# q and k taken out of PSUM by ScalarE in two passes, the moves of the softmax sums issued by SyncE, and several steps of a pair put elsewhere

## The chip, the cores and the metric

The kernel runs on one core of a Trainium2 chip. A core has a matrix engine (TensorE, PE in the rows, with its weight loads as PEld), three engines for elementwise work (VectorE = DVE, ScalarE = ACT, GpSimd = POOL), an engine that mostly issues transfers (SyncE = SP), an on-chip memory (SBUF) and the accumulator memory that PE writes (PSUM, eight banks). Each engine runs its own instructions in order; they meet through semaphores. The metric is device time in microseconds (us) of one execution; lower is better.

## The reference

The input is x of 8 batches, 512 rows and 256 columns, and a context of 64 rows for each batch.

```python
x = x + cross_attention(layernorm(x), ctx, ctx)         # 16 heads, one shared k and v
x = x + moe(layernorm(x))
# moe: a gate picks 2 of 4 experts for every batch; each expert is an encoder layer
qkv = x @ iw.T + ib                                      # 256 -> 3 * 256, 16 heads of 16
attn = softmax(q @ k.T / sqrt(16))                       # 512 x 512 for each head
x = layernorm(x + (attn @ v) @ ow.T + ob)
x = layernorm(x + relu(x @ l1w.T + l1b) @ l2w.T + l2b)   # 256 -> 1024 -> 256
out = sum over the two chosen experts of gate_weight * x
```

All of it is in float32. The kernel keeps the precision of the large products by splitting each operand into a high part (rounded to the matrix engine's fast format, fp32r) and a low part (what is left), and adding three products.

## The kernel before

Stage A does the cross attention and prepares the experts' weights; a small stage computes the gate. Stage B, which the change touches, goes through 16 pairs (a batch and one of its two chosen experts), one after the other. Each pair has two phases, and the phases of neighbouring pairs are interleaved by hand: while the attention of pair i runs, the engines also make q, k and v of pair i+1 and do everything behind the attention (division, output projection, first norm, feed-forward, second norm) for pair i-1.

The attention of a pair has 32 steps, s = 0 to 31. In each step PE computes two heads' scores for a block of 128 keys (`scores`, tile b_st, L1002), and, 11 steps ahead, two heads' scores for the row maxima (`maxima`, tile b_max, L982). VectorE reduces b_max to maxima (`reduce_max`, L1362), ScalarE takes the exponential of b_st (L1175), and every other step PE multiplies by v (`times_v`, L1017). b_st and b_max exist once, so the scores of step s+1 wait for the exponential of step s, and the maxima of step s+1 for the reduction of step s.

The other work is put into the steps by tables at the top of stage B (QK_STEPS, V_STEPS, ... say in which step an engine does which tile). It shares two PSUM banks, `b_shared0` and `b_shared1`, in a fixed order (ORDER): a tile may be written only when the tile before it in the same bank has been taken out. The names that the prediction uses:

- q and k of pair i+1: PE makes four tiles (`qk_tile`, L959). VectorE takes each out of its bank with bias and scale (`full_qk`, L1345); ScalarE rounds it to the high part (`high_part`, L1128); POOL subtracts for the low part (`low_part`, L1206); SP's `fill_stacks` (L824) spreads the parts over the partitions.
- v: PE L969, taken by VectorE (`take_v`, L1354).
- The softmax's sums: ScalarE copies b_o to o_raw after every 8 steps (`take_o`, L1143). SP moves the outputs to o_flat (`gather_o`, L830). POOL issues the transfer of the sums to z_turned (`turn_sums`, L1232), VectorE inverts them (`invert_sums`, L1418), POOL sends the inverses to a scratch in HBM (L1238) and brings them back spread over the partitions (rz_b, L1245), and VectorE multiplies (`divide`, L1424). This chain runs twice in each pair, for the halves c = 0 and c = 1 of the heads. Ahead of each transfer POOL does a tiny addition (L1226) behind the wait.
- Behind the attention: the high and low parts of the divided output (L1147 on ScalarE, L1211 on POOL), the projection (`project`, L1030), the first norm (`first_begin`, `first_end`), the transposes of its result (`turn_y`, L1038, taken by L1156 and L1393), the hidden layer (`hidden_chunk`, L1051, taken by ScalarE twice, L1160 and L1163, low part by POOL, L1217), the second product (`feed_forward`, L1063) and the second norm (`second_begin`, `second_end`).

SP has one queue for nearly all loads; each of its transfers is issued in the order in which they are written, and a wait in front of one holds back all behind it. POOL's transfers go through a queue of their own.

Of the kernel before, what the change touches and what calls it, by code (L numbers as in the profile page):

```python
# [684 lines left out]
def stage_b(nc, dram, x2_dram, x2T_dram, w_dram, z_dram, out, keep):  # L685

    with ExitStack() as ctx:
# [71 lines left out]
        def in_order(pair_iteration):  # L759

            def run(eng):
                pair_iteration(0, 0, PAIRS)
                pair_iteration(1, 1, PAIRS - 1)
                for batch in range(1, B):
                    pair_iteration(batch * TOPK, 2, PAIRS - batch * TOPK)
                    pair_iteration(batch * TOPK + 1, 3, PAIRS - batch * TOPK - 1)
# [174 lines left out]
        def _(pe):  # L941
# [92 lines left out]
            def turn_y(i, t):  # L1034
                pe.wait_ge(y1_ready, (i - 1) * T + (t + 1))
                bank = slot(i, TURN_Y + t)
                for c in range(C):
                    last = pe.transpose(bank[:, c * P:(c + 1) * P], y1[:, t, c * P:(c + 1) * P], ident[:])  # L1038
                last.then_inc(slot_mm[bank_of(TURN_Y + t)], 1)
# [503 lines left out]
```

## Time and profile before

| what | us |
|---|---|
| median of 3 runs | 2109.52 (2107.61 to 2115.76) |
| the profiled execution | 2097.78 |
| its span | 2096.1 |
| PE busy | 1755.2 (84%) |
| VectorE busy | 1315.0 (63%) |
| ScalarE busy | 971.8 (46%) |
| POOL busy | 726.3 (35%) |

The span is the time from the first to the last instruction. Stage A and the gate fill the first 436 us of it, the 16 pairs the rest. The pairs in the middle take 97 us each on average. PE's mean granted clock is 0.916 of full speed.

### The profile page before, as it was taken

The page shows a single profiled execution, that of the slowest core. Times are in us where ns is not written, and L with a number is a line of the kernel's source. Part 1 is how long each engine was busy: PE and PEld are TensorE (multiplying, and loading weights), DVE is VectorE, ACT ScalarE, POOL GpSimd, SP SyncE. Part 2 cuts the span into 40 slices and gives each one's busy share as a digit, 9 for nine tenths or more (in the row PEclk, how much of TensorE's full clock was granted, in tenths as well). Part 3 has the DMA queues.
Part 4 walks back from the last instruction along what each step waited for, and adds up shares of the span by engine and source line. Part 5 has one row for each costly group of instructions (what it writes and reads, how often), then busy time and mean ns, then how long its engine had stood idle before and what let it go on. Part 6 is the DMA issues. An engine that isn't in the chain of part 4 may idle for free.

```text
span 2096.1 us, 27893 instructions
## 1 busy us (share of the span) xinstructions
PE 1755.2 (84%) x9292; PEld 980.9 (47%) x9292; DVE 1315.0 (63%) x2301; ACT 971.8 (46%) x1316; POOL 726.3 (35%) x851
## 2 busy tenths in 40 slices
PE   6788888727799898889989888999888988888856
PEld 2455555413245454454545354545444454545335
DVE  0577777536575666768575757666575856585623
ACT  3344343303454545455545545455545454555532
POOL 0344544411042434333333334343333333333333
PEclk9999999867889999999989999989999998999987
DMA  3245544353464546464445646454646455553430
GB/s 74 93 161 178 183 163 170 145 130 64 111 168 109 147 128 152 118 156 127 124 123 131 162 105 176 120 133 124 163 130 141 117 134 127 124 145 76 143 112 10
DMA packets 149133, 272.52 MB, mean 130 GB/s; under 512 B 26642, under 2 KB 66194, under 8 KB 146834
## 3 DMA queue, kind: packets, MB, share of 16 engines
q1 hardware_dynamic: 141330, 261.47, 45.4%
q0 software_dynamic: 7680, 9.49, 2.2%
q8 instruction: 68, 1.11, 0.2%
q14 instruction: 55, 0.45, 0.1%
HBM read 164.41 MB, written 46.66 MB: 101 GB/s over the span
## 4 chain that ended last, share of the span: by engine, by line
PE 41%; DVE 15%; DMA 11%; issue 6%; POOL 3%; ACT 2%; SPq 0%; DVEq 0%; POOLq 0%; ACTq 0%
DMA rz_b<-z_scratch 9%; PE b_shared L1063 8%; PE b_shared L1051 6%; PE b_st L1002 6%; DVE neg_max L1362 6%; PE b_max L982 6%; PE b_o L1017 6%; PE b_shared L959 3%; PE b_shared L969 2%; DVE stats_b L1365 2%; PE b_shared L1030 2%; DVE r L1369 1%; POOL qk_parts L1206 1%; PE b_shared L1038 1%; DVE r L1382 1%
## 5 line engine op out<-in xcount | busy, mean ns | idle before, releaser
L1362 DVE TENSOR_REDUCE neg_max<-b_max 128x2 f32<-128x1024 f32 x512 | 625.6, 1222 | 325.1 <-PE b_max L982 323.8
L1175 ACT ACTIVATE prob_b<-b_st 128x1024 f32<-128x1024 f32 x512 | 524.6, 1025 | 573.6 <-PE b_st L1002 570.9
L982 PE MATMUL b_max<-stack 48*128 48x512 f32 x1024 | 248.6, 480 | 127.3 <-DVE neg_max L1362 115.1
L1017 PE MATMUL b_o<-prob_b,v_aug 128*32 128x512 f32 x2048 | 302.2, 665 | 0.1
L1002 PE MATMUL b_st<-stack 49*128 49x512 f32 x1024 | 269.9, 522 | 15.2 <-ACT prob_b L1175 10.3
L1222 POOL TENSOR_TENSOR rstd_b<-var_eps_b,minus_half_b 128x1 f32<-128x1 f32 x128 | 92.3, 721 | 503.2 <-DVE var_eps_b L1368 503.2
L1217 POOL TENSOR_TENSOR hid_parts<-hid_full,hid_parts 128x512 fp32r<-128x512 f32 x128 | 165.8, 1295 | 187.3 <-ACT hid_full L1163 185.6
L1002 PEld LDWEIGHTS b_st<-stack 49*128 49x128 f32 x1024 | 101.7, 192 | 263.5 <-issue 145.4
L1063 PE MATMUL b_shared<-w,hid_parts 128*128 128x256 f32 x1536 | 204.8, 292 | 6.3 <-POOL hid_parts L1217 5.2
L1063 PEld LDWEIGHTS b_shared<-w,hid_parts 128*128 128x128 f32 x1536 | 193.0, 199 | 26.9 <-issue 19.6
L982 PEld LDWEIGHTS b_max<-stack 48*128 48x128 f32 x1024 | 106.8, 203 | 189.5 <-DVE neg_max L1362 167.8
L959 PE MATMUL b_shared<-x2T_b,w_a 128*128 128x512 f32 x384 | 115.3, 441 | 18.1 <-DMA x2T_b<-x2T_scratch 18.1
L1206 POOL TENSOR_TENSOR qk_parts<-qk,qk_parts 128x512 fp32r<-128x512 f32 x64 | 82.0, 1282 | 137.0 <-ACT qk_parts L1128 136.9
L416 POOL TENSOR_TENSOR attn<-attn,rz 128x384 f32<-128x384 f32 x32 | 46.9, 1467 | 237.0 <-DVE rz L481 237.0
L238 PE MATMUL a_scores<-G,xnT 128*128 (+1 forms) x256 | 122.9, 604 | 7.3 <-ACT VW L365 6.8
L258 PE MATMUL a_bank<-VW,attnT 128*128 128x256 f32 x512 | 117.7, 383 | 1.1 <-ACT attnT L323 1.1
L1051 PE MATMUL b_shared<-act_parts,w_a 128*128 128x512 f32 x384 | 105.6, 421 | 5.8 <-DVE act_parts L1393 5.5
L1424 DVE TENSOR_TENSOR o_flat<-o_flat,rz_b 128x512 f32<-128x512 f32 x32 | 27.4, 856 | 132.1 <-DMA rz_b<-z_scratch 132.1
L1160 ACT ACTIVATE hid_parts<-b_shared,b_hid 128x512 fp32r<-128x512 f32 x128 | 88.1, 688 | 44.4 <-PE b_shared L1051 41.2
L1030 PE MATMUL b_shared<-w_out,act_parts 128*128 128x256 f32 x384 | 70.2, 325 | 44.5 <-DVE v_aug L1354 21.7
L258 PEld LDWEIGHTS a_bank<-VW,attnT 128*128 128x128 f32 x512 | 96.0, 192 | 14.0 <-ACT attnT L323 1.7
L1051 PE MATMUL b_shared<-act_parts,w_b 128*128 128x512 f32 x384 | 99.3, 402 | 0.0
(128 smaller groups left out, 2263.0 us busy)
## 6 DMA issues: line engine op xcount, KB each, us to landing
w_a<-w_scratch SPq DMA_DIRECT2D x32, 1024.0 KB, 5.7
stack<-qk_parts SPq DMA_DIRECT2D x256, 128.0 KB, 5.0
w<-w_scratch SPq DMA_DIRECT2D x64, 512.0 KB, 4.5
w_scratch<-w_parts SPq DMA_DIRECT2D x48, 512.0 KB, 3.0
stack<-qk_parts SPq DMA_DIRECT2D x256, 64.0 KB, 4.6
w_b<-w_scratch SPq DMA_DIRECT2D x16, 1024.0 KB, 6.2
w_full<-in_w_all SPq DMA_DIRECT2D x48, 256.0 KB, 3.8
rows<-in_rows SPq DMA_DIRECT2D x16, 768.0 KB, 4.8
```

What stands on the lines that cost most here:

```text
L238: last = pe.matmul(score_banks[t % 2][:, half * 512:(half + 1) * 512], xnT[:, t % 2, c, :], G[:, c, half * 8:half * 8 + 8, bass.ds(b, 1), ...
L258: last = pe.matmul(out_bank[:, 0:D], attnT[:, m, :], VW[:, m, :], start=(m == 0), stop=(m == M - 1))
L959: last = pe.matmul(bank[:], w_a[:, a, c, u * P:(u + 1) * P], x2T[:, b, c, :], start=(c == 0 and (a, b) == (0, 0)), stop=(c == C - 1 and (a ...
L982: last = pe.matmul(max_banks[:, k, :], q_stack[stack_rows(h, 0), h // 2, qc * P:(qc + 1) * P], k_stack[stack_rows(h, 0), h // 2, :], start ...
L1002: last = pe.matmul(st_banks[:, k, :], k_stack[stack_rows(h, 1), h // 2, kc * P:(kc + 1) * P], q_stack[stack_rows(h, 1), h // 2, :], start= ...
L1017: last = pe.matmul(o_bank[32 * j:32 * j + 32, :], v_aug[:, odd, kc, first:first + VW], prob[:, (s - 1 + j // 2) % RING, j % 2, :], start=( ...
L1030: last = pe.matmul(bank[:, 0:D], act_parts[:, a, c, t * P:(t + 1) * P], w_out[:, b, c, :], start=(c == 0 and (a, b) == (0, 0)), stop=(c == ...
L1051: last = pe.matmul(bank[:], w_1[:, a, c, m % 4 * P:(m % 4 + 1) * P], act_parts[:, b, c, :], start=(c == 0 and (a, b) == (0, 0)), stop=(c = ...
L1063: last = pe.matmul(bank[:, 0:D], hid_parts[:, a, m, t * P:(t + 1) * P], w_2[:, b, m, :], start=(m == 0 and (a, b) == (0, 0)), stop=(m == M ...
L1175: act.activation(prob[:, s % RING, :, :].rearrange("p n q -> p (n q)"), st_banks[:].rearrange("p n q -> p (n q)"), ACT.Exp).then_inc(prob_ ...
L1217: pool.tensor_tensor(hid_parts[:, 1, m, :], hid_full[:, m % 2, :], hid_parts[:, 0, m, :].bitcast(F32), ALU.subtract).then_inc(hid_low, 1)
L1362: dve.tensor_reduce(neg_max[:, g, qc, half:HG:2], max_banks[:], X, ALU.max, negate=True).then_inc(max_done, 1)
```

## The change

ScalarE now takes q and k out of PSUM itself, twice: once as the high part, once in full, both with the bias. The scale 1/4 of the scores moves into the exponential. POOL's transfers of the sums and inverses are issued by SP, and POOL's tiny additions go. The q and k tiles are made two steps later. The four pairs of transposes of the first norm's result become two groups of four, so stage B's shared banks see 26 tiles in a pair instead of 28. The last second norm of a pair ends in step 0 of the next pair, the division of half c = 0 stands in step 28 instead of 24, and v is taken ahead of the first norm in a step. At the start of stage B the first transpose of maxima comes after 8 steps of maxima instead of 11.

```diff
-QK_STEPS = {0: (0,), 2: (1,), 4: (2,), 6: (3,)}
+QK_STEPS = {2: (0,), 4: (1,), 6: (2,), 8: (3,)}
-TURN_Y_STEPS = {16: (0,), 18: (1, 2), 19: (3,)}
+TURN_Y_STEPS = {16: (0,), 19: (1,)}
-QK_TAKEN = {1: (0,), 3: (1,), 5: (2,), 7: (3,)}
-QK_HIGH = {4: (0,), 5: (1,), 6: (2,), 8: (3,)}
+QK_TAKEN = {4: (0,), 5: (1,), 7: (2,), 9: (3,)}
-SECOND_END = {27: (0,), 28: (1,), 30: (2,), 31: (3,)}
+SECOND_END = {27: (0,), 28: (1,), 30: (2,)}
...
                 sp.wait_ge(o_sb, n * GROUPS + (g + 1))
                 row = 64 * (g % 2)
                 sp.dma_start(o_flat[row:row + 64, g // 2, :], o_raw[0:P:2, g % 2, :]).then_inc(o_moved[g % 2], DMA)
+                turn_sums(n, g)
...
                 load_w_out(e_here)
                 load_x2(i)
                 gather_o(i, 1)
+                inverses_out(i, 0)
+                inverses_back(i, 0)
                 shift_rows(i, 3)
...
-            def high_part(n, u):
-                act.wait_ge(slot_taken[bank_of(QK + u)], slot_count(n - 1, QK + u))
+            def take_qk(i, u):
+                bank = slot(i, QK + u)
                 for g in range(GROUPS):
-                act.copy(qk_parts[:, u % 2, Q_HIGH if u < 2 else K_HIGH, :], qk32[:, u % 2, :]).then_inc(qk_high, 1)
+                act.activation(qk_parts[:, u % 2, Q_HIGH if u < 2 else K_HIGH, :], bank[:], ACT.Identity,
+                               bias=b_qk[:, u:u + 1]).then_inc(qk_high, 1)
+                act.activation(qk32[:, u % 2, :], bank[:], ACT.Identity,
+                               bias=b_qk[:, u:u + 1]).then_inc(slot_taken[bank_of(QK + u)], 1)
...
             def low_part(n, u):
                 pool.wait_ge(qk_high, n * 4 + (u + 1))
+                pool.wait_ge(slot_taken[bank_of(QK + u)], slot_count(n - 1, QK + u))
...
-                    if left > 1:
-                        for u in QK_TAKEN.get(s, ()):
-                            full_qk(i, u)
+                        for t in V_TAKEN.get(s, ()):
+                            take_v(i, t, (before + 1) % 2)
...
-            def of_last_pair(i, s, before):
+                if s == 0 and i > 1:
+                    second_end(i - 1, T - 1, False)
...
-                    if s == 24:
+                    if s == 28:
                         divide(i, 0)
```

The first place where instructions move is ScalarE between steps 3 and 10 of a pair (prob_b is the exponential, shift the turned maxima, qk_parts the high part, qk the full value, act_parts<-o_flat the high part of the divided output). Before:

```order
L1175 ACTIVATE prob_b<-b_st 128x1024 x2
L1128 CAST qk_parts<-qk 128x512
L1175 ACTIVATE prob_b<-b_st 128x1024
L1128 CAST qk_parts<-qk 128x512
L1134 CAST shift<-b_turn 4x512
L1175 ACTIVATE prob_b<-b_st 128x1024
```

Now, at the same place and to the end of step 9:

```order
L1153 ACTIVATE qk_parts<-b_shared,b_qk 128x512
L1157 ACTIVATE qk<-b_shared,b_qk 128x512
L1164 CAST shift<-b_turn 4x512
L1205 ACTIVATE prob_b<-b_st 128x1024 x2
L1153 ACTIVATE qk_parts<-b_shared,b_qk 128x512
L1157 ACTIVATE qk<-b_shared,b_qk 128x512
L1205 ACTIVATE prob_b<-b_st 128x1024 x2
L1177 CAST act_parts<-o_flat 128x512
L1153 ACTIVATE qk_parts<-b_shared,b_qk 128x512
L1157 ACTIVATE qk<-b_shared,b_qk 128x512
```

Each tile now takes two passes that read the bank itself, and the fourth tile's passes stand behind the cast of the divided output in step 9.

The second place is POOL in steps 2 to 12 (qk_parts is the low part, x_b the bias of the projection, act_parts the low part of the divided output). Before:

```order
L1232 DMA z_turned<-o_raw 32x1x64
L1206 TENSOR_TENSOR qk_parts<-qk,qk_parts 128x512
L1226 TENSOR_TENSOR spare_pool<-minus_half_b 128x1
L1238 DMA z_scratch<-rz_turned 64x64
L1206 TENSOR_TENSOR qk_parts<-qk,qk_parts 128x512 x2
L1226 TENSOR_TENSOR spare_pool<-minus_half_b 128x1
L1245 DMA rz_b<-z_scratch 128x1x512
L1250 TENSOR_TENSOR x_b<-x_b,rows 128x1024
L1206 TENSOR_TENSOR qk_parts<-qk,qk_parts 128x512
L1211 TENSOR_TENSOR act_parts<-o_flat,act_parts 128x512
```

Now:

```order
L1242 TENSOR_TENSOR act_parts<-o_flat,act_parts 128x512
L1237 TENSOR_TENSOR qk_parts<-qk,qk_parts 128x512 x3
L1258 TENSOR_TENSOR x_b<-x_b,rows 128x1024
L1237 TENSOR_TENSOR qk_parts<-qk,qk_parts 128x512
L1242 TENSOR_TENSOR act_parts<-o_flat,act_parts 128x512
```

The transfers are gone; the fourth low part of q and k still stands directly ahead of the low part of the divided output.

The third place is SP in steps 17 to 23 of a pair. Before:

```order
L816 DMA acc<-out 128x4x256
L797 ISA
L797 DMA w_out<-w_scratch 128x1024
L813 DMA x_b<-x_scratch 128x4x256
L830 DMA o_flat<-o_raw 64x512
L834 DMA stack<-shift 2x2x512
```

Now:

```order
L811 DMA acc<-out 128x4x256
L792 ISA
L792 DMA w_out<-w_scratch 128x1024
L808 DMA x_b<-x_scratch 128x4x256
L825 DMA o_flat<-o_raw 64x512
L831 DMA z_turned<-o_raw 32x1x64
L837 DMA z_scratch<-rz_turned 64x64
L844 DMA rz_b<-z_scratch 128x1x512
L848 DMA stack<-shift 2x2x512
```

The three transfers of the sums now stand in SP's queue behind the loads of acc, w_out and x_b and ahead of the next row of shifts.

## Rows read from the trace of the kernel before

**Rows 1.** Page, part 1: busy us, share, instructions.
```profile
PE 1755.2 (84%) x9292; PEld 980.9 (47%) x9292; DVE 1315.0 (63%) x2301; ACT 971.8 (46%) x1316; POOL 726.3 (35%) x851
```

**Rows 2.** Waits of PE, 674 to 1938: waiter, awaited, us, times, longest.
```profile
PE b_max L982 <- DVE neg_max L1362: 84.8, 41, 5.1
...
PE b_shared L1063 <- POOL hid_parts L1217: 1.9, 2, 1.6
```

**Rows 3.** Timeline of PE, steps 0 to 11: start, us, instruction, [idle before].
```profile
1344.99 0.49 PE L1002 MATMUL b_st<-stack 49*128 49x512 f32 x2
...
1345.77 1.66 PE L959 MATMUL b_shared<-x2T_b,w_a 128*128 128x512 f32 x6
...
1350.51 0.79 PE L982 MATMUL b_max<-stack 48*128 48x512 f32 x2 [2.66 <-DVE neg_max L1362]
...
1370.99 0.50 PE L1002 MATMUL b_st<-stack 49*128 49x512 f32 x2
1373.05 0.49 PE L982 MATMUL b_max<-stack 48*128 48x512 f32 x2 [1.57 <-DVE neg_max L1362]
...
1375.66 0.79 PE L1002 MATMUL b_st<-stack 49*128 49x512 f32 x2
```

**Rows 4.** Stretches: busy us of each engine, then granted clock, DMA share, GB/s.
```profile
1351.00:1361.00 10.00, 10.00 (x42) 4.45 (x40) 6.22 (x7) 4.06 (x5) 0.87 (x3) 0.69 0.80 259
1391.00:1402.00 11.00, 10.46 (x43) 3.71 (x42) 8.21 (x17) 5.36 (x9) 4.61 (x7) 0.53 0.95 183
```

**Rows 5.** Group of line 1345: count, busy us, mean ns, idle before.
```profile
L1345 DVE TENSOR_SCALAR qk<-b_shared,b_qk 128x512 f32<-128x512 f32 x64 | 47.7, 745 | 6.5 <-PE b_shared L959 4.8 <-POOL qk_parts L1206 1.3
```

**Rows 6.** Timeline of ACT, two passes over one bank in step 20.
```profile
1403.71 0.69 ACT L1160 ACTIVATE hid_parts<-b_shared,b_hid 128x512 fp32r<-128x512 f32 x1 [0.99 <-PE b_shared L1051]
1404.30 0.68 ACT L1163 ACTIVATE hid_full<-b_shared,b_hid 128x512 f32<-128x512 f32 x1
```

**Rows 7.** Timeline of POOL, steps 10 and 25.
```profile
1370.02 1.29 POOL L1206 TENSOR_TENSOR qk_parts<-qk,qk_parts 128x512 fp32r<-128x512 f32 x1
1372.60 1.27 POOL L1211 TENSOR_TENSOR act_parts<-o_flat,act_parts 128x512 fp32r<-128x512 f32 x1 [1.29 <-ACT act_parts L1147]
...
1424.08 1.51 POOL L1217 TENSOR_TENSOR hid_parts<-hid_full,hid_parts 128x512 fp32r<-128x512 f32 x1 [3.12 <-ACT hid_full L1163]
```

**Rows 8.** Timeline of DVE, steps 11 to 31.
```profile
1376.93 1.23 DVE L1362 TENSOR_REDUCE neg_max<-b_max 128x2 f32<-128x1024 f32 x1 [2.12 <-PE b_max L982]
...
1392.78 1.23 DVE L1362 TENSOR_REDUCE neg_max<-b_max 128x2 f32<-128x1024 f32 x1 [0.95 <-PE b_max L982]
...
1405.29 0.55 DVE L1418 RECIPROCAL rz_turned<-z_turned 64x64 f32<-64x64 f32 x1 [2.11 <-DMA z_turned<-o_raw]
1407.40 1.22 DVE L1362 TENSOR_REDUCE neg_max<-b_max 128x2 f32<-128x1024 f32 x1 [1.56 <-PE b_max L982]
...
1423.77 0.69 DVE L1424 TENSOR_TENSOR o_flat<-o_flat,rz_b 128x512 f32<-128x512 f32 x1 [5.87 <-DMA rz_b<-z_scratch]
...
1447.49 1.42 DVE L1374 SCALAR_TENSOR_TENSOR r<-r,rstd_b,rows 128x256 f32<-128x256 f32 x1 [0.51 <-POOL rstd_b L1222]
...
1449.35 1.22 DVE L1362 TENSOR_REDUCE neg_max<-b_max 128x2 f32<-128x1024 f32 x1
```

**Rows 9.** DMA issues from 1396 to 1399: engine, count, KB, us to landing.
```profile
o_flat<-o_raw SPq DMA_DIRECT2D x1, 128.0 KB, 9.2
z_turned<-o_raw POOLq DMA_DIRECT2D x1, 8.0 KB, 7.3
```

**Rows 10.** Timeline of SP, the issue of the gather in step 18.
```profile
1398.46 0.55 SPq L830 DMA_DIRECT2D o_flat<-o_raw  x1
```

**Rows 11.** Timeline of PE, steps 22 and 26.
```profile
1409.15 0.40 PE L982 MATMUL b_max<-stack 48*128 48x512 f32 x2
...
1425.65 0.79 PE L982 MATMUL b_max<-stack 48*128 48x512 f32 x2 [2.28 <-DVE neg_max L1362]
1426.37 5.54 PE L1063 MATMUL b_shared<-w,hid_parts 128*128 128x256 f32 x36
```

More of the change, by code:

```diff
@@ L761, in run @@
             def run(eng):
[L762 to L766, printed above, removed]
+                for i in range(PAIRS):
+                    pair_iteration(i, i if i < 2 else 2 + i % 2, PAIRS - i)
             return run
@@ L1032, in project, with turn_y @@
                 last.then_inc(slot_mm[bank_of(PROJ + t)], 1)
[L1034 to L1036 removed]
+            def turn_y(i, k):
+                pe.wait_ge(y1_ready, (i - 1) * T + (2 * k + 2))
+                bank = slot(i, TURN_Y + k)
                 for c in range(C):
[L1038 to L1039 removed]
+                    for t in (2 * k, 2 * k + 1):
+                        at = (2 * c + t % 2) * P
+                        last = pe.transpose(bank[:, at:at + P], y1[:, t, c * P:(c + 1) * P], ident[:])
+                last.then_inc(slot_mm[bank_of(TURN_Y + k)], 1)
             def hidden_chunk(i, m):
@@ L1080, in _ @@
                 v_tile(-1, t)
-            for s in range(LEAD):
+            for s in range(8):
                 maxima(0, s)
             turn_maxima(0, 0)
+            for s in range(8, LEAD):
+                maxima(0, s)
             def iteration(i, before, left):
@@ L1153, in of_last_pair @@
                     o_high_part(i - 1, 1)
-                for t in TURN_Y_STEPS.get(s, ()):
-                    bank = slot(i, TURN_Y + t)
-                    act.copy(act_parts[:, 0, :, t * P:(t + 1) * P],
-                             bank[:, 0:D].rearrange("p (c n) -> p c n", c=C)).then_inc(y1T_high, 1)
+                for k in TURN_Y_STEPS.get(s, ()):
+                    bank = slot(i, TURN_Y + k)
+                    act.copy(act_parts[:, 0, :, 2 * k * P:(2 * k + 2) * P],
+                             bank[:].rearrange("p (c n) -> p c n", c=C)).then_inc(y1T_high, 1)
                 for m in HID_TAKEN.get(s, ()):
@@ L1326, in _, with step @@
             dve.wait_ge(consts_set, 2)
-            OWN = T * 3 + T * 4 + 1
             own = [0]
-            def step(n, ins):
+            def step(ins):
                 own[0] += 1
                 ins.then_inc(dve_step, 1)
-                dve.wait_ge(dve_step, n * OWN + own[0])
+                dve.wait_ge(dve_step, own[0])
             def slot(i, n):
@@ L1445, in of_last_pair @@
                     second_end(i, t, before % 2)
-            for u in range(4):
-                full_qk(-1, u)
             for t in range(T):
```

131 lines of the change are left out of this document (53 added, 78 removed).

## The prediction

> **What bounds the kernel now.** The page's busy times come first: PE is busy 84% of the span, VectorE 63%, ScalarE 46% and POOL 35% [rows 1]. PE is the fullest engine, but not full, so next come its waits in the 13 middle pairs. The largest by far is the maxima waiting for VectorE's reduction, 84.8 us in 41 waits, about three in each pair [rows 2]. So I took one pair (its step 0 begins at 1344.99) and read PE's timeline through it. The three waits are in step 1 (2.66), step 10 (1.57) and step 26 (2.28) [rows 3, 11]. Behind the first stands VectorE finishing the last pair's second norm; behind the other two stands `divide`, waiting for rz_b (for step 26 in [rows 8]). Last, the clock by stretch: 0.69 in the ten us behind the first wait, 0.53 from 1391 to 1402 [rows 4], with 1.0 and 0.5 the two levels (2.4 and 1.2 GHz). At half clock the same matmuls take twice as long, so a wait costs more than itself.
>
> The sum is made for this one pair and taken 14 times (pairs 2 to 15; two more have no neighbour on one side).
>
> **VectorE's relief.** Four takes of q and k go, 4 x 0.745 = 3.0 us a pair [rows 5]. In steps 1 to 8 PE is the engine that runs without a pause: between 1351 and 1361 it is busy 10.00 of 10.00 us, VectorE 6.22 [rows 4]. I cost this relief at nothing. ScalarE gains at most four double passes, 4 x 1.27 = 5.1 us a pair (1.27 is from the start of the first pass to the end of the second, 1403.71 to 1404.98 [rows 6]), and drops four casts. At 46% it can carry that, except where somebody waits for it, which is step 10.
>
> **Steps 0 to 9.** They take 1370.99 - 1344.99 = 26.0 us [rows 3]. The seam behind this pair shows what the one in front hides: VectorE waits 0.51 for the root, runs the second norm's end and starts the next pair's reduction of step 0 at 1449.35. Without that end the reduction starts where the wait began, 1449.35 - 1446.98 = 2.37 us earlier [rows 8]. Two things eat it. The wait in step 1 had a q tile of 1.66 us in front of it [rows 3], done for nothing; now the first tile is in step 2 and one more comes in step 8, so 1.66 us of PE work leaves the shadow. And the moved norm end now delays the reduction of step 1, by an estimated 0.4. Left are 0.3 us. The half clock adds to it: 0.69 over 10 us means 6.2 us at half speed [rows 4], which cost 3.1. It followed a wait of 2.66 us; the new pattern has waits of about 0.8, 1.0 and 0.3 close together. Whether the clock then holds no row shows. Ends: +0.3 and +3.4. I take half the clock's price, +1.8.
>
> **Step 10.** It takes 1375.66 - 1370.99 = 4.67 us with 1.57 of waiting for the division c = 1 [rows 3]. That wait should go: SP issues the three transfers itself, with little queued ahead. But the fourth q/k tile is now taken in step 9, behind the exponential and behind the cast of the divided output. The projection's first matmul waits for its bank until both passes are done (1.27, [rows 6]); its last two wait for the low part of the divided output, and POOL still does the tile's low part first: 1.29 + 1.27 = 2.56 us more [rows 7]. In sum 0.55 + 1.27 + 2.56 = 4.4 us behind step 9's exponential (0.55 for the cast is an estimate). PE needs an estimated 1.8 us from there to those two matmuls (scores, maxima and four of six matmuls), so it waits some 2.6 where it waited 1.57. Take -0.8; ends -1.1 and -0.6.
>
> **Steps 11 to 16.** Here VectorE sets the pace: from the reduction of step 11 to that of step 17 are 1392.78 - 1376.93 = 15.85 us, in three double steps of 5.09, 5.01 and 5.75, the last with 0.95 of waiting for PE [rows 8]. Taking v ahead of the norm removes that one wait, since the projection's last tile stood behind v; VectorE's own work stays. +0.65.
>
> **Steps 17 to 22.** The sums' transfer z_turned goes to SP, behind the gather. The gather was issued at 1398.46 [rows 10] and landed 9.2 us later, at 1407.7; POOL's transfer landed after 7.3 [rows 9], and VectorE inverted at 1405.29 after waiting 2.11 [rows 8]. On SP's queue it lands behind the gather. SP comes to it about 1 us earlier, since v is taken earlier and the loads in front are released by that. So VectorE can invert at about 1406.9 and go on to the reduction at 1407.5, where 1407.40 stands now [rows 8]; step 22's maxima are at 1409.15 [rows 11] and need that reduction, 1.23 us, ended. No wait in this pair, about 1 us in pairs with a longer backlog. Transposes in two groups win and lose about alike. Take -0.3; ends -3.2 and +1.0.
> The Trainium skill (DMA: Bandwidth & Descriptors, section Queues, rings and completion order) says that descriptors of one such queue are consumed in ring order on each engine, while an engine takes turns between queues. The two landings above agree: the late, small transfer of the other queue overtook. [...]
>
> **Step 26.** PE waits 2.28 us for VectorE, which waits 5.87 for rz_b [rows 8, 11]. With the division in step 28 and rz_b issued right after the inversion, both go. Late next is POOL: the second product needs the eighth low part of the hidden layer, which POOL ends at 1424.08 + 1.51 = 1425.6 [rows 7]. The product starts at 1426.37 now [rows 11], so 0.8 us are left of the 2.28; PE does wait for POOL there in the few places where the division is early (1.9 us in two waits [rows 2]). The 36 matmuls behind took 5.54 us at a clock partly halved, worth up to 1.2 more. Take +1.2; ends +0.8 and +2.0.
>
> **Sum.** 1.8 - 0.8 + 0.65 - 0.3 + 1.2 = 2.55 us a pair, 14 x 2.55 = 36 us. All low ends give -2.55 (0.3 - 1.1 + 0.65 - 3.2 + 0.8), that is 36 us lost; all high ends give +6.5, 90 us. For the first pair, the last and the start of stage B I take 0. The profiled execution's 2097.78 less 36 is 2062. It lies 11.7 under the median of the runs, 2109.5; from that median the forecast is 2073.
>
> **Rivals.**
> - Slower: the sums wait in SP's queue. Place: the inversion in step 20. For it: the gather ahead of it already needs 9.2 us to land [rows 9]. Against it: VectorE has 1.56 us to spare there [rows 8]. It decides once z_turned lands about 2 us later than now; at 5 us later PE stands 3.2 us and the matmuls behind it run at half clock for some us, which eats every other gain: 14 x 2.55 lost, 2145.
> - Faster: the waits become too short for the clock to fall. Then the high ends hold, 2109.5 - 90 = 2019. For it: the half clock follows the waits of over 1.5 us. Against it: step 10 keeps a wait of over 2 us, and the stretch at 0.53 [rows 4] has little waiting of its own.
> - No change: each removed wait is replaced. Steps 0 to 9 give 0.3, step 10 -1.1, steps 11 to 16 0.65, 17 to 22 -0.3, step 26 0.8: 0.35 a pair, 2105.
>
> **How the numbers follow.** Forecast 0.40, slower rival 0.22, clock rival 0.18, no change 0.20. A difference of 0.5%, 10.5 us, is about what a measurement of this kernel can tell from none. Faster by more: 0.38 + 0.18 + 0.04 = 0.60; within: 0.02 + 0.02 + 0.12 = 0.16; slower: 0.20 + 0.04 = 0.24. The range for 8 in 10 runs from the clock rival to just short of the slower one's full price, 2015 to 2140; the forecast's own is 2045 to 2095.
>
> **What would show it.** Right: in a middle pair no wait of VectorE for rz_b; PE's first projection waits for POOL's act_parts or ScalarE's qk; PE's wait at the second product is for POOL's hid_parts; the reduction at the seam starts without the norm's end ahead of it; pairs of 94 to 95 us. Wrong: VectorE's wait for z_turned in step 20 above 4 us, PE idle in step 22, or pairs under 92 us with a clock near 1.0. The forecast falls if the clock in steps 1 to 4 and 17 to 19 behaves otherwise than halfway.

## The result: 1% slower, and where the time went

The changed kernel takes 2132.1 us (median of 4 runs, 2126.8 to 2140.6) against 2112.6 for the kernel before on the same chip: ratio 1.0098, interval 1.0055 to 1.0142. The forecast was 2073, faster. Its range, 2015 to 2140, holds the time; its direction is wrong.

The page of the changed kernel, part 1 (busy us, share, instructions; before in [rows 1]):

```profile
PE 1788.4 (84%) x9292; PEld 990.7 (47%) x9292; DVE 1254.5 (59%) x2189; ACT 999.5 (47%) x1348; POOL 627.1 (29%) x594
```

VectorE and POOL are relieved, by 60 and 99 us. PE, with the same 9292 matmuls, is busy 33 us longer in a span that is 31.5 us longer (2127.6). Equal work that takes longer means a lower clock: 0.894 against 0.916.

PE's waits in the changed kernel, from 680 to 1945 (waiter, awaited, us, times, longest; before in [rows 2]):

```profile
PE b_max L1002 <- DVE neg_max L1348: 53.1, 61, 1.7
PE b_shared L1050 <- POOL act_parts L1242: 23.9, 13, 1.9
PE b_shared L1084 <- POOL hid_parts L1248: 19.4, 12, 1.6
PE b_st L1022 <- ACT prob_b L1205: 18.6, 25, 0.8
PE b_shared L1050 <- ACT qk L1157: 10.7, 13, 0.8
```

The maxima's wait for VectorE has shrunk, and four others have come or grown, each once or twice in every pair. Two more, which the rows of the kernel before left out, are gone (same view, kernel before):

```profile
PE b_shared L1030 <- DVE v_aug L1354: 20.1, 13, 1.6
PE b_shared L1038 <- DVE act_parts L1393: 16.8, 13, 1.6
```

I then read, for every pair (counted from 0; pair 9 of the kernel before is the one that the sum was made on), where its 32 steps begin (the score matmuls' rows), PE's idle time (gaps above 0.15 us), and each stretch's length and granted clock c. 2 x (1 - c) x length is its time at half clock. The means over pairs 2 to 14, in us:

| steps | before | now | forecast gain | gain | PE idle | half clock |
|---|---|---|---|---|---|---|
| 0 to 9 | 24.71 | 24.82 | +1.8 | -0.1 | 2.8, now 2.1 | 3.4, now 6.3 |
| 10 | 4.80 | 6.27 | -0.8 | -1.5 | 1.8, now 2.7 | 1.4, now 2.7 |
| 11 to 16 | 15.89 | 14.56 | +0.65 | +1.3 | 2.4, now 0.3 | 1.5, now 4.1 |
| 17 to 22 | 21.89 | 24.06 | -0.3 | -2.2 | 1.6, now 4.1 | 5.2, now 4.5 |
| 23 to 25 | 8.80 | 8.83 | 0 | 0 | 0 | 0 |
| 26 | 8.02 | 7.05 | +1.2 | +1.0 | 2.0, now 1.6 | 1.6, now 0.5 |
| 27 to 31 | 13.34 | 13.66 | 0 | -0.3 | 0 | 0 |
| pair | 97.44 | 99.27 | +2.55 | -1.8 | 10.6, now 10.7 | 13.1, now 18.1 |

13 x 1.83 = 23.8 us are lost here, 7.0 in the first pair (76.4 us, now 83.4; its time at half clock is 25.3, now 52.7), 1.6 in the second, 2.0 in the last; stage B's start and the tail give back 2.7. PE idles as long as before, at other places, and runs 5.0 us a pair longer at half clock.

What half clock costs can be read inside the kernel before. Stretches of two neighbouring pairs, long and short (steps 0 to 9, 10, 26 of each; busy us of PE, PEld, DVE, ACT, POOL, then granted clock, DMA share, GB/s):

```profile
1344.99:1370.99 26.00, 23.34 (x119) 10.56 (x116) 17.96 (x25) 13.74 (x17) 11.40 (x13) 0.87 0.55 163
1370.99:1375.66 4.67, 3.10 (x20) 2.33 (x16) 3.57 (x4) 2.02 (x3) 2.42 (x4) 0.86 0.93 251
1422.88:1431.85 8.97, 6.69 (x45) 5.82 (x41) 4.63 (x9) 2.45 (x4) 3.02 (x4) 0.81 0.46 121
...
1445.10:1468.34 23.24, 20.59 (x119) 9.46 (x116) 17.98 (x25) 13.75 (x17) 11.42 (x13) 1.00 0.58 160
1468.34:1472.43 4.09, 2.55 (x20) 1.85 (x17) 3.54 (x4) 2.02 (x3) 2.36 (x4) 1.00 1.01 311
1519.31:1526.24 6.93, 5.22 (x44) 4.53 (x40) 4.63 (x9) 2.46 (x4) 2.81 (x4) 1.00 0.53 154
```

And the short pair's seam (PE; start, us, instruction, idle before):

```profile
1445.87 1.67 PE L959 MATMUL b_shared<-x2T_b,w_a 128*128 128x512 f32 x6
1447.46 0.50 PE L1002 MATMUL b_st<-stack 49*128 49x512 f32 x2
1450.62 0.50 PE L982 MATMUL b_max<-stack 48*128 48x512 f32 x2 [2.65 <-DVE neg_max L1362]
1451.05 1.06 PE L1017 MATMUL b_o<-prob_b,v_aug 128*32 128x512 f32 x8
```

The same matmuls wait the same 2.65 us behind the same reduction; in one pair the clock falls ([rows 3]: 0.79 instead of 0.50 for the maxima), in the next it doesn't. From pair 8 to 14 the kernel before alternates: pairs of 94.2 to 95.2 us with under 7 us at half clock, pairs of 100.1 to 102.9 with over 20. In steps 0 to 9 it is 23.2 us without and 25.9 with 6.8 us at half clock: 0.4 us for each. By that price, an estimate from these stretches alone, 5.0 us more are worth 2.0 us a pair, a little more than the loss; runs 5 and 11 below price it lower. The pair on which the sum was made was a long one.

Now the changed kernel's pair 9, steps 0 to 9, 10, 11 to 16, 17 to 19 (from pair 5 on all are within 0.3 us):

```profile
1369.23:1394.41 25.18, 22.85 (x119) 10.40 (x115) 16.01 (x21) 15.01 (x20) 8.24 (x6) 0.86 0.59 164
1394.41:1400.68 6.27, 3.61 (x20) 2.69 (x16) 1.90 (x3) 2.96 (x5) 2.88 (x3) 0.78 0.45 147
1400.68:1415.25 14.57, 14.30 (x88) 7.21 (x88) 12.24 (x28) 6.61 (x7) 1.64 (x3) 0.86 0.63 111
1415.25:1425.46 10.21, 6.84 (x35) 2.29 (x34) 7.87 (x14) 4.04 (x5) 2.61 (x4) 0.83 1.03 226
```

Three places fall to half clock in every one of these pairs: behind the seam, behind step 10, in step 19. Step 10 on PE, then POOL and ScalarE ahead of it:

```profile
1394.81 0.50 PE L1002 MATMUL b_max<-stack 48*128 48x512 f32 x2
1396.13 0.71 PE L1050 MATMUL b_shared<-w_out,act_parts 128*128 128x256 f32 x4 [0.82 <-ACT qk L1157]
1398.68 0.79 PE L1050 MATMUL b_shared<-w_out,act_parts 128*128 128x256 f32 x2 [1.84 <-POOL act_parts L1242]
1399.27 1.48 PE L989 MATMUL b_shared<-w_b,x2T_b 128*128 128x256 f32 x6
```
```profile
1396.13 1.28 POOL L1237 TENSOR_TENSOR qk_parts<-qk,qk_parts 128x512 fp32r<-128x512 f32 x1 [1.33 <-ACT qk L1157]
1397.36 1.26 POOL L1242 TENSOR_TENSOR act_parts<-o_flat,act_parts 128x512 fp32r<-128x512 f32 x1
```
```profile
1394.21 0.61 ACT L1177 CAST act_parts<-o_flat 128x512 fp32r<-128x512 f32 x1
1394.72 0.69 ACT L1153 ACTIVATE qk_parts<-b_shared,b_qk 128x512 fp32r<-128x512 f32 x1
1395.30 0.69 ACT L1157 ACTIVATE qk<-b_shared,b_qk 128x512 f32<-128x512 f32 x1
```

Cast, two passes, two subtractions stand in a row, and PE waits for the end of it twice. The v tile behind takes 1.48 us instead of the 0.84 that it takes at full clock (run 1). Steps 17 to 20, PE and then VectorE:

```profile
1416.67 0.49 PE L1002 MATMUL b_max<-stack 48*128 48x512 f32 x2 [0.92 <-DVE neg_max L1348]
...
1418.49 0.50 PE L1002 MATMUL b_max<-stack 48*128 48x512 f32 x2
1419.71 0.51 PE L1022 MATMUL b_st<-stack 49*128 49x512 f32 x2 [0.72 <-ACT prob_b L1205]
1421.94 0.80 PE L1002 MATMUL b_max<-stack 48*128 48x512 f32 x2 [1.72 <-DVE neg_max L1348]
...
1426.97 0.47 PE L1072 MATMUL b_shared<-act_parts,w_a 128*128 128x512 f32 x1 [0.79 <-issue]
```
```profile
1420.06 0.69 DVE L1379 TENSOR_TENSOR act_parts<-b_shared,act_parts 128x512 fp32r<-128x512 f32 x1
1420.67 1.22 DVE L1348 TENSOR_REDUCE neg_max<-b_max 128x2 f32<-128x1024 f32 x1
...
1426.18 0.69 DVE L1379 TENSOR_TENSOR act_parts<-b_shared,act_parts 128x512 fp32r<-128x512 f32 x1 [2.18 <-ACT act_parts L1186]
```

PE has nothing in step 18 (the transposes that stood there are gone), the doubled low part runs ahead of the reduction that PE waits for in step 19, and the hidden layer in step 20 starts behind the low part of the second group.

The wait in step 17 is another one. The kernel before has none there; it has 1.55 us in step 16, for VectorE's take of v. In both kernels VectorE works almost without a pause from the reduction of step 11 to that of step 19: 21.3 us before, with 2.3 idle, and 20.8 now, with 1.9 idle (means over the same pairs). So of the 1.3 us that steps 11 to 16 gain, 0.9 stand as a wait for VectorE in step 17 instead.

### The profile page after: what moved, and what is told of

The parts are those of the page before. It is cut to its first block, busy times and chain, and to the rows that moved or that the text cites. A ratio compares the mean times of both kernels' runs of the same rounds, so it can differ in the third digit from the quotient of the medians.

```text
span 2127.6 us, 27545 instructions
## 1 busy us (share of the span) xinstructions
PE 1788.4 (84%) x9292; PEld 990.7 (47%) x9292; DVE 1254.5 (59%) x2189; ACT 999.5 (47%) x1348; POOL 627.1 (29%) x594
## 4 chain that ended last, share of the span: by engine, by line
PE 46%; DVE 18%; issue 5%; ACT 3%; POOL 3%; DMA 3%; SPq 1%; ACTq 0%; POOLq 0%; DVEq 0%
PE b_shared L1072 9%; DVE neg_max L1348 9%; PE b_o L1037 7%; PE b_shared L1084 7%; PE b_st L1022 7%; PE b_max L1002 6%; PE b_shared L979 5%; PE b_shared L989 2%; DVE r L1355 2%; DVE stats_b L1351 2%; ACT prob_b L1205 1%; PE b_shared L1050 1%; DVE r L1360 1%; DMA stack<-shift 1%; POOL hid_parts L1248 1%
## 5 line engine op out<-in xcount | busy, mean ns | idle before, releaser
L1002 PE MATMUL b_max<-stack 48*128 48x512 f32 x1024 | 257.3, 498 | 91.5 <-DVE neg_max L1348 78.4
L1037 PE MATMUL b_o<-prob_b,v_aug 128*32 128x512 f32 x2048 | 316.1, 694 | 0.1
L1022 PE MATMUL b_st<-stack 49*128 49x512 f32 x1024 | 279.1, 540 | 36.2 <-ACT prob_b L1205 30.3
L1253 POOL TENSOR_TENSOR rstd_b<-var_eps_b,minus_half_b 128x1 f32<-128x1 f32 x128 | 92.1, 719 | 552.1 <-DVE var_eps_b L1354 552.1
L1084 PE MATMUL b_shared<-w,hid_parts 128*128 128x256 f32 x1536 | 197.3, 286 | 26.9 <-POOL hid_parts L1248 25.8
L1084 PEld LDWEIGHTS b_shared<-w,hid_parts 128*128 128x128 f32 x1536 | 185.4, 192 | 45.6 <-POOL hid_parts L1248 30.7
L979 PE MATMUL b_shared<-x2T_b,w_a 128*128 128x512 f32 x384 | 125.1, 471 | 18.2 <-DMA x2T_b<-x2T_scratch 18.2
L979 PEld LDWEIGHTS b_shared<-x2T_b,w_a 128*128 128x128 f32 x384 | 79.9, 222 | 54.7 <-issue 39.6
```

Of the source, the lines that this page charges most:

```text
L979: last = pe.matmul(bank[:], w_a[:, a, c, u * P:(u + 1) * P], x2T[:, b, c, :], start=(c == 0 and (a, b) == (0, 0)), stop=(c == C - 1 and (a ...
L1002: last = pe.matmul(max_banks[:, k, :], q_stack[stack_rows(h, 0), h // 2, qc * P:(qc + 1) * P], k_stack[stack_rows(h, 0), h // 2, :], start ...
L1022: last = pe.matmul(st_banks[:, k, :], k_stack[stack_rows(h, 1), h // 2, kc * P:(kc + 1) * P], q_stack[stack_rows(h, 1), h // 2, :], start= ...
L1037: last = pe.matmul(o_bank[32 * j:32 * j + 32, :], v_aug[:, odd, kc, first:first + VW], prob[:, (s - 1 + j // 2) % RING, j % 2, :], start=( ...
L1084: last = pe.matmul(bank[:, 0:D], hid_parts[:, a, m, t * P:(t + 1) * P], w_2[:, b, m, :], start=(m == 0 and (a, b) == (0, 0)), stop=(m == M ...
```

## The experiments

Thirteen kernels, each against the kernel before in its own batch (its median there: 2110.9 to 2123.9). "Pair", idle and half clock are means over pairs 2 to 14 of the profiled execution, which is one of the runs and lies up to 10 us off their median (run 9, where it is the longest of nine).

| kernel | us | ratio to before (interval) | pair | idle | half clock |
|---|---|---|---|---|---|
| 1 POOL's order swapped | 2077.6 | 0.980 (0.975 to 0.985) | 95.5 | 9.9 | 10.0 |
| 2 tile in step 0 | 2154.3 | 1.017 (1.010 to 1.024) | 100.9 | 10.5 | 21.8 |
| 3 low part in step 18 | 2113.4 | 0.996 (0.993 to 0.999) | 98.5 | 11.2 | 14.2 |
| 4 waits filled, too long | 2125.9 | 1.004 (1.001 to 1.007) | 98.6 | 3.7 | 1.3 |
| 5 order swapped and filled | 2058.2 | 0.967 (0.960 to 0.974) | 94.5 | 5.7 | 2.6 |
| 6 VectorE's takes | 2046.3 | 0.963 (0.956 to 0.971) | 93.4 | 8.3 | 7.1 |
| 7 four groups | 2120.5 | 0.998 (0.995 to 1.002) | 97.9 | 10.6 | 14.2 |
| 8 before with ScalarE's takes | 2191.5 | 1.033 (1.025 to 1.041) | 104.2 | 14.7 | 22.8 |
| 9 ScalarE's takes early | 2093.0 | 0.989 (0.985 to 0.993) | 97.4 | 9.3 | 13.6 |
| 10 as 6, low part in step 18 | 2035.3 | 0.966 (0.961 to 0.971) | 92.1 | 8.5 | 3.4 |
| 11 as 10, filled | 2016.3 | 0.957 (0.953 to 0.961) | 91.7 | 4.4 | 0.5 |
| 12 as 11, sums on POOL's queue | 2008.4 | 0.945 (0.938 to 0.952) | 91.9 | 4.5 | 1.8 |
| 13 as 11, ScalarE's takes early | 2045.6 | 0.963 (0.956 to 0.970) | 93.4 | 5.1 | 2.1 |

### 1. What stands ahead on POOL

```diff
+                if before:
+                    o_low_part(i - 1, 1)
                 if left > 1:
                     low_part(i + 1, 3)
-                if before:
-                    o_low_part(i - 1, 1)
```

> The changed kernel, with POOL's low part of the divided output's second half (L1242) ahead of the fourth low part of q and k (L1237) instead of behind it. Theory A (step 10 pays for what stands ahead on ScalarE and POOL): PE's wait for act_parts in step 10 falls from 1.84 us by POOL's 1.29 to about 0.55, step 10 from 6.27 to about 5.0 us; if the half-speed stretch of steps 10 to 12 (6.7 us at half clock in each pair) goes with the wait, another 3 us. So 1.3 to 4.5 us a pair, 20 to 65 us over 15 pairs: 2065 to 2112. Rival B (steps 11 to 17 are paced by VectorE, which takes up whatever PE gains): 2125 to 2135.

The run took 2077.6, as theory A had it. Step 10 falls to 3.35 us; PE, in step 10 of its pair 4:

```profile
885.70 0.49 PE L1002 MATMUL b_max<-stack 48*128 48x512 f32 x2
887.02 0.94 PE L1050 MATMUL b_shared<-w_out,act_parts 128*128 128x256 f32 x6 [0.83 <-ACT qk L1157]
887.80 0.84 PE L989 MATMUL b_shared<-w_b,x2T_b 128*128 128x256 f32 x6
```

The wait for POOL is gone, not only shorter by 1.29: the low part now runs while PE waits for ScalarE. With it goes the time at half clock in steps 10 to 16, 6.8 us a pair in the changed kernel and none here. A pair is 3.8 us shorter, twice what the change had lost: one swap of two instructions turns the changed kernel into one that is 2% faster than before.

### 2. A tile in the shadow of the seam

```diff
-QK_STEPS = {2: (0,), 4: (1,), 6: (2,), 8: (3,)}
+QK_STEPS = {0: (0,), 4: (1,), 6: (2,), 8: (3,)}
```

> The changed kernel, with the first q tile of a pair made in step 0 again instead of step 2; the other three and ScalarE's takes stay. Theory A (without that tile PE has nothing to do while VectorE finishes the second norm at the seam): PE's 0.77 and 1.09 us of waiting in step 1 are filled by the tile, steps 0 to 9 fall from 25.0 to 23.4 us, and to about 21 if the 6.8 us at half clock in steps 2 and 3 go too: 25 to 60 us less, 2070 to 2107. Rival B (the seam is VectorE's chain of reductions and norms, the tile only moves): steps 0 to 9 stay at 25, 2127 to 2137. Rival C (the clock falls at the seam whatever PE does there): about 2107.

The run took 2154.3, slower, which no theory said. Steps 0 to 9 do gain 0.5 us: the waits of steps 1 and 2 fall from 2.1 to 0.7 us, and 0.8 come back in step 3. But in all 13 pairs the clock now also falls in steps 20 to 22 (6.1 us a pair at half clock; in the changed kernel 1.0, in two of the pairs), though PE idles only 0.3 us there. Why it falls there, no run shows.

### 3. The doubled low part behind the reduction

```diff
-TURN_Y_LOW = {17: (0,), 19: (1,)}
+TURN_Y_LOW = {18: (0,), 19: (1,)}
```

> The changed kernel, with VectorE's low part of the first transposed group behind step 18's reduction instead of ahead of it (step 17). Theory A (the wide low part delays the reduction that PE waits for in step 19): PE's 1.72 us in step 19 fall to about 1.1, steps 17 to 19 from 10.24 to about 9.6 us, 0.6 us a pair, and up to 1.8 more if the 3.5 us at half clock in step 19 go: 10 to 35 us less, 2097 to 2122. Rival B (the hidden layer waits for the second group anyway): the time goes into step 20, 2127 to 2137.

The run took 2113.4, as theory A had it: the idle time of steps 17 to 19 falls from 3.4 to 2.8 us and they take 8.9 us instead of 10.2. Of this, 0.4 come back in steps 20 to 22.

### 4. Waits filled with useless matmuls

```diff
+            def fill(n):
+                for _ in range(n):
+                    pe.matmul(turn_bank[64:96, 0:P], ident[:, 0:32], ident[:], start=True, stop=True)
```

> The changed kernel, with small matmuls of no use (ident times ident into unused rows of b_turn) in PE's queue ahead of the instructions that wait in steps 1, 10, 17, 19 and 20, about as long as each wait (0.7 to 1.7 us). Theory A (what the change lost is clock: 17.1 us at half clock in each pair, which follow PE's idle time): the waits are filled, the half-clock time goes, and a pair falls from 99.0 to about 91 us: 15 x 8 = 120 us less, about 2010; half of it, 2070, if only some of the stretches go. Rival B (the clock doesn't depend on what PE does in these waits): no change or slower by what the fill sticks out, 2130 to 2160.

The run took 2125.9, between both theories' ranges. The half clock goes nearly everywhere (18.1 to 1.3 us a pair), so what PE does in its waits bears on the clock. But one fill is two matmuls and took twice what I had planned, as in step 19:

```profile
913.20 0.49 PE L1028 MATMUL b_st<-stack 49*128 49x512 f32 x2
913.62 2.59 PE L1010 MATMUL b_turn<-ident 128*32 128x128 f32 x22
916.14 0.50 PE L1004 MATMUL b_max<-stack 48*128 48x512 f32 x2
```

Eleven fills took 2.59 us where 1.72 were waited. Steps 17 to 19 need 10.06 us at full clock with them, so this run doesn't price the clock.

### 5. Order swapped, and fills of the right size

Runs 1 and 4 together, with 3, 4, 2, 4, 2, 5 and 3 fills.

> The kernel of the run with POOL's order swapped, plus fill matmuls in PE's queue ahead of the waits that it keeps in steps 1, 10, 17, 19 and 20, now sized by the measured 0.128 us of one (0.25 us for each fill): 3 and 4 in step 1, 2 in step 10, 4 in step 17, 2 and 5 in step 19, 3 in step 20. Theory A (half-speed time costs half of itself wherever it is): the 10.1 us at half clock in a pair of that run go, 95.5 falls to 91 to 92 us, 2020 to 2035. Rival B (most half-speed time lies beside VectorE's chain, which ends last in these steps whatever PE's clock is; the first filled run took 10.07 us in steps 17 to 19 at full clock, the changed kernel 10.24 partly at half): only steps 0 to 9 and 20 to 22 give something, 93.5 to 95.5 us a pair, 2050 to 2080.

The run took 2058.2, 19 us under run 1 and in rival B's range: 7.4 us less at half clock a pair gave 1.05 us net. Steps 17 to 19 fall by 1.0 (9.72 to 8.70); part of the rest is fill that sticks out, and step 26 falls to half clock in most pairs.

### 6. and 8. The takes alone

Run 6 is the changed kernel with VectorE's single take, ScalarE's cast and the old steps of the tiles; run 8 is the kernel before with nothing but the double takes and their steps. The edit in its core (run 6; run 8 is the reverse):

```diff
-QK_STEPS = {2: (0,), 4: (1,), 6: (2,), 8: (3,)}
+QK_STEPS = {0: (0,), 2: (1,), 4: (2,), 6: (3,)}
-QK_TAKEN = {4: (0,), 5: (1,), 7: (2,), 9: (3,)}
+QK_TAKEN = {1: (0,), 3: (1,), 5: (2,), 7: (3,)}
+QK_HIGH = {4: (0,), 5: (1,), 6: (2,), 8: (3,)}
...
-            def take_qk(i, u):
+            def high_part(n, u):
...
+            def full_qk(i, u):
```

> The changed kernel with q and k taken by VectorE once and cast by ScalarE as before, their tiles in steps 0, 2, 4 and 6 again; all other edits kept. Theory A (the double takes make step 10 late: the fourth tile's two passes and its low part stand ahead of what the projection needs): step 10 falls from 6.27 to 3.5 to 4.0 us, the tile in step 0 fills the seam; 2.3 us and more a pair, 2075 to 2100. Rival B (the moves of the sums and the two groups of transposes lost the time, the takes are neutral): 2120 to 2135. Rival C (VectorE's 3 us a pair come back on the path of steps 1 to 7): above 2135.

> The kernel before, with only this edit: ScalarE takes q and k twice out of PSUM, with the tiles and takes in the changed kernel's steps and the scale in the exponential. Theory A (this edit alone makes step 10 late): step 10 goes from 4.8 to 6 to 6.5 us, 20 us slower than before, 2125 to 2145. Rival B (VectorE's relief pays and the rest of the change lost it): 2080 to 2105.

The runs took 2046.3 and 2191.5: theory A's direction in both, and further than its ranges. Without the double takes and their steps the rest of the change is worth 3.7%; the double takes with their steps cost the kernel before 3.3%. In run 6 steps 0 to 9 take 22.7 us, step 10 takes 2.84, and from step 0 to 16 half clock is nearly gone (0.5 us a pair). VectorE's four takes are back there, and among PE's waits from pair 2 to 14 none is for them; that fits the forecast's price of nothing for their removal. Step 10 in run 6, then in run 8:

```profile
967.79 0.50 PE L1003 MATMUL b_max<-stack 48*128 48x512 f32 x2
968.23 1.30 PE L1051 MATMUL b_shared<-w_out,act_parts 128*128 128x256 f32 x6
```
```profile
1320.99 0.50 PE L981 MATMUL b_max<-stack 48*128 48x512 f32 x2 [2.94 <-DVE neg_max L1361]
1321.76 0.71 PE L1029 MATMUL b_shared<-w_out,act_parts 128*128 128x256 f32 x4 [0.28 <-ACT qk L1133]
1324.30 0.80 PE L1029 MATMUL b_shared<-w_out,act_parts 128*128 128x256 f32 x2 [1.83 <-POOL act_parts L1219]
```

Run 8 has both: the old wait for VectorE, and the same 1.83 us for POOL's act_parts.

### 7. Four groups of transposes

```diff
-TURN_Y_STEPS = {16: (0,), 19: (1,)}
+TURN_Y_STEPS = {16: (0,), 18: (1, 2), 19: (3,)}
```

and what belongs to it (28 slots, takes of one group each).

> The changed kernel with the transposes of the first norm's result in four groups again (steps 16, 18, 18, 19). Theory A (with two groups PE has nothing to do in step 18 while VectorE makes the last norm, and the second, wider group ends later): steps 17 to 22 fall from 24.1 to about 22 us, 2 us a pair, 2095 to 2110. Rival B (VectorE's chain of the fourth norm sets these steps either way): 2120 to 2135.

The run took 2120.5, the near end of rival B's range. Steps 17 to 22 take 23.4 us: the two groups carry 0.7 of that stretch's loss of 2.2, where run 3's edit gave back 1.0 (23.1). The other 1.5 isn't lost by the groups. Of it, 0.7 lie in steps 17 to 19: with four groups PE waits for VectorE 1.1 us in step 17 and 1.55 in step 18, where the kernel before waits 1.3 in step 18 alone and 1.55 in step 16. The last 0.8 lie in steps 20 to 22, which run 0.9 us longer at half clock here and wait 0.3 us longer. No run takes these apart. Steps 11 to 22 as a whole take 37.7 us, as in the kernel before (37.8): what steps 11 to 16 gain, the steps behind them lose.

### 9. and 13. ScalarE's takes at a better place

```diff
-QK_STEPS = {2: (0,), 4: (1,), 6: (2,), 8: (3,)}
+QK_STEPS = {0: (0,), 4: (1,), 6: (2,), 7: (3,)}
-QK_TAKEN = {4: (0,), 5: (1,), 7: (2,), 9: (3,)}
+QK_TAKEN = {4: (0,), 5: (1,), 7: (2,), 8: (3,)}
```

Run 9 is the changed kernel with this; run 13 has also POOL's swap, the low part in step 18 and the fills of run 11.

> The changed kernel with ScalarE's double takes kept but ahead of the projection: the tiles in steps 0, 4, 6 and 7, the takes in steps 4, 5, 7 and 8 (the fourth was in step 9). Theory A (what costs is the place of the fourth take, behind which the projection's bank and its low part stand): step 10 falls from 6.27 to about 3 us, 99.3 us a pair to about 95, and with the tile in step 0 about the time of the run with VectorE's takes, 2045 to 2080. Rival B (the two passes themselves hold up ScalarE, the exponentials and PE wherever they stand): 2100 to 2135, with PE's waits for ScalarE in steps 4 to 8.

> The filled kernel, but with ScalarE's double takes instead of VectorE's takes, placed early (tiles in steps 0, 4, 6 and 7, takes in steps 4, 5, 7 and 8) and with POOL's low part of the divided output ahead of the fourth low part of q and k: everything that hid the takes' price through waits or clock is taken away. Theory A (the double passes cost by their place and through the clock alone): within 12 us of the filled kernel with VectorE's takes, 2005 to 2028. Rival B (ScalarE's passes stand between exponentials that PE waits for, in steps 3 to 10, whatever the place): 1.5 us and more a pair above it, 2038 to 2070.

Run 9 took 2093.0, which misses both ranges: step 10 falls to 3.95 (theory A said about 3), but the pairs of its profile keep 13.6 us at half clock. Run 13 took 2045.6, which is rival B, 29 us above run 11. The double takes still cost 1.7 us a pair, 1.5 of it in steps 0 to 9; 1.6 us more at half clock explain some 0.6. PE in steps 2 and 3 of run 13:

```profile
1236.35 0.50 PE L1004 MATMUL b_max<-stack 48*128 48x512 f32 x2 [0.40 <-DVE neg_max L1364]
1237.07 0.50 PE L1028 MATMUL b_st<-stack 49*128 49x512 f32 x2 [0.23 <-ACT prob_b L1221]
1238.16 0.49 PE L1004 MATMUL b_max<-stack 48*128 48x512 f32 x2 [0.59 <-DVE neg_max L1364]
```

By the code, a double take writes qk_parts itself and must wait until the stacks have been filled from it; so the takes begin in step 4, with two banks the tiles can't run ahead, and steps 2 and 3 have no tile to put in PE's waits. That this is the price of the passes was read from these rows and the code, and not run by itself.

### 10. to 12. The best of it, and the sums' queue

Run 10 is run 6 with run 3's edit. Run 11 adds fills of 0.25 us (1 in step 1, 3 in 17, 2 and 4 in 19, 2 in 20, 5 in 26). Run 12 gives the sums' three transfers back to POOL:

```diff
-                turn_sums(n, g)
...
-                inverses_out(i, 0)
-                inverses_back(i, 0)
```

> The run with VectorE's takes, plus the low part of the first transposed group in step 18 instead of 17. Theory A: PE's 1.72 us of waiting in step 19 fall to 1.1 and the half-speed stretch behind it gets rarer: 0.6 to 1.5 us a pair, 2025 to 2038. Rival B (the hidden layer's wait in step 20 takes it): 2042 to 2055.

> That kernel (VectorE's takes, low part in step 18) with fill matmuls of 0.25 us each in PE's queue ahead of its waits: 1 in step 1, 3 in step 17, 2 and 4 in step 19, 2 in step 20, 5 in step 26. Theory A (half-speed time still costs half of itself): the 7 us at half clock in a pair go, 3 us a pair, 1990 to 2010. Rival B (with PE faster, the transfers of the sums and shifts in SP's queue end last, as PE's waits for the shift rows in step 8 of that run hint): 2020 to 2045.

> The filled kernel with VectorE's takes, with the transfers of the sums and inverses issued by POOL through its own queue again. Theory A (behind SP's gather the sums land late: in that kernel VectorE waits 4.4 to 6.2 us for z_turned in step 20 of the middle pairs, and PE stands 0.6 to 1.9 us in step 22): VectorE's wait falls to about 2 us, steps 20 to 22 from 14.87 to about 13.6 us, PE's waits in steps 6 and 8 get shorter: 1.3 to 3 us a pair, 1975 to 1997. Rival B (POOL's additional instructions and the division's late inverses take it back): 2010 to 2035.

Run 10 took 2035.3, as theory A had it. Run 11 took 2016.3, between the ranges: 2.9 us a pair less at half clock brought 0.45. What now ends late are the sums: VectorE in step 20 of run 11, then of run 12, then in step 8 of run 12:

```profile
1268.86 0.55 DVE L1421 RECIPROCAL rz_turned<-z_turned 64x64 f32<-64x64 f32 x1 [5.50 <-issue]
```
```profile
1256.57 0.55 DVE L1432 RECIPROCAL rz_turned<-z_turned 64x64 f32<-64x64 f32 x1 [2.65 <-issue]
...
1225.19 0.94 DVE L1438 TENSOR_TENSOR o_flat<-o_flat,rz_b 128x512 f32<-128x512 f32 x1 [0.92 <-DMA rz_b<-z_scratch]
```

Run 12 took 2008.4, between the ranges too. On POOL's queue VectorE's wait for the sums falls from 5.3 to 2.3 us on average, and steps 20 to 22 fall from 14.87 to 13.56 us, as expected. In run 11 the inversion starts between 1.1 us before and 0.6 after the landing of the gather that SP issued ahead of the sums; in run 12 it starts 3.4 us before it on average. The Trainium skill (DMA: Bandwidth & Descriptors, section Queues, rings and completion order) says that each DMA engine consumes the descriptors of SP's queue in ring order, though a later one may finish its write before an earlier one. Run 11 agrees. In run 12 POOL also issues the sums about 0.5 to 2 us ahead of the gather, where SP issued them 0.6 behind it; how much of the 3 us is the queue's and how much the earlier issue's, no run shows. But rz_b comes late again, and step 10 rises from 2.74 to 4.46. The pairs gain 0.4 us if pair 13 is left out of both (91.6 to 91.2; its step 10 took 10.8 us here and 9.2 in the kernel before) and lose 0.2 with it, and the first pair gains 6.4 (80.9 to 74.5). The two medians are from different batches. Run 11 is 4.3% faster than the kernel before, run 12 5.5%.

## The prediction, step by step

- VectorE's relief at nothing: run 6 bears it out, since PE waits for none of the takes there.
- Steps 0 to 9, +1.8, measured -0.1. The idle time did fall, from 2.8 to 2.1 where 2.66 to 2.1 was forecast. The step that failed is half the price of the half clock as a gain. It was read from a pair in which the clock falls; in the short pairs it doesn't, so there was less to win, and the changed kernel falls to half clock behind the seam in 12 of the 13 pairs (6.3 us a pair, 3.4 before).
- Step 10, -0.8, measured -1.5. The mechanism and the wait were right (2.6 forecast, 2.66 measured, on the two engines named). Mis-sized is what follows: in steps 10 to 16 the clock is halved for 6.8 us in each pair, 2.9 us before (run 1 takes away the wait for POOL, and with it all of this), and the sum had no term for it. I had named the longer wait and not priced its tail, while pricing such a tail elsewhere.
- Steps 11 to 16, +0.65, measured +1.3: the idle time is nearly gone as said, and more of it than the one wait counted. But the prediction itself had VectorE set the pace here, and VectorE comes to the reduction of step 19 only 0.5 us earlier. PE waits 0.9 us for it in step 17, where it waited for nothing before. To book the removed wait as a gain, and not to follow it into the next stretch, was a failed step.
- Steps 17 to 22, -0.3, measured -2.2: as large a miss as that of steps 0 to 9. I looked at z_turned, which came as forecast in pair 9 (VectorE waits 1.87 us, PE doesn't); on average VectorE waits 2.9 us there, 2.1 before, and inverts between 0.4 us before and 0.5 after the gather has landed. "Transposes in two groups win and lose about alike" was a sentence without a row. PE lost its work in step 18, the doubled low part delayed the reduction, and the hidden layer waits for the second group: with step 17's wait, 4.1 us idle where 1.6 were. Run 7 puts 0.7 of the 2.2 on the two groups and leaves 0.7 to the waits for VectorE in steps 17 and 18; for the last 0.8, in steps 20 to 22, no cause is shown. One row behind this step was misread too: z_turned was issued 0.5 us ahead of the gather, so these two landings show no late transfer that overtakes. What it did overtake is w_out, issued 0.4 us ahead of it and landed 7.8 us later, 0.1 to 0.2 us behind z_turned (the rows below, from the kernel before). The gather itself is overtaken in pair 14, where z_turned is issued 0.4 us behind it and lands 0.4 us ahead.

```profile
1397.55 0.39 SPq L797 DMA_DIRECT2D w_out<-w_scratch  x1
1397.94 0.67 POOL L1232 DMA_DIRECT2D z_turned<-o_raw  x1
```

- Step 26, +1.2, measured +1.0, with a wait for POOL as said, but of 1.6 us where 0.8 was forecast. That the size fits is in part luck: it was read from a long pair, in which this step takes 8.97 us, while in the short pair 10 it takes 6.93 and the changed kernel's 6.81 wins next to nothing.
- The first pair at 0: it lost 7.0 us, with half clock in it doubled. It isn't from the takes (run 8 has 75.8). The three kernels with the sums on POOL's queue (before, runs 8 and 12) have first pairs of 74.5 to 76.4 us, the other twelve of 78.2 to 84.8; run 12 gained 6.4 there. That this is the cause in the changed kernel too was not run by itself.
- The multiplication by 14: pair 9 has 100.1 us where the mean is 97.4. The largest terms were those in which it differs from its neighbours.
- Rivals. "Each removed wait is replaced" came nearest in mechanism, 10.6 us of idle time before and 10.7 now, and was priced without the clock. The slower rival named the wrong place: the sums' queue does cost, but only once the other waits are gone (run 11). That the double takes at their place are the slower rival, 86 us between the changed kernel and run 6 by medians, I didn't see: I counted ScalarE's busy share, 46%, and not what stands in line behind the fourth tile.

## What to carry to other kernels

Make the sum on several neighbouring cycles, not on one: two of them here had the same wait at the seam and nearly the same in step 10, and differed by 6 us. When a step is handed to an idle engine, list in order what stands between it and the next consumer, on every engine it passes; two engines that are busy 47% and 29% of the time held the path for 2.7 us in every cycle. Before removing an engine's share of the work, look whether it hides a wait: PE's transposes in step 18 did (0.7 us a pair, run 7), and so did its tile in step 0 (0.5 us in steps 0 to 9 of run 2, though that kernel was slower as a whole). And when another engine sets the pace, follow a removed wait on until that engine's next result is due: of 1.3 us won in steps 11 to 16 here, 0.9 stood as a wait in step 17.

## What the runs showed of the hardware

One and the same wait of 2.65 us was followed by full clock in one pair and by half clock in the next; a time at half clock cost 0.4 of itself in steps 0 to 9 of the kernel before, and 0.36 to 0.47 in steps 17 to 19 of run 6 (8.7 us without, 10.3 with 4.5 us of it, 9.65 with 2.1). Small matmuls of no use, put where PE would wait, kept the clock up (18.1 to 1.3 us of half clock a pair in run 4). Where they were sized by the measured length of one they gained 1.05 and 0.45 us a pair net (runs 5 and 11), about 0.15 for each us at half clock that went: in run 11 steps 17 to 19 fall by 0.5 us, and steps 20 to 22 grow by 0.6.
